# Weight quarters in the order 2, 0, 3, 1 in the routed tiles and the expert stage, expert loads unrolled on SyncE

### What is the reference?

```python
# expert stage: three shared experts, two experts of the batch's type, a gate
idx_a, idx_b = type_idx, type_idx + 1
out_a = einsum('bsf,bfd->bsd', relu(einsum('bsd,bdf->bsf', x, expert_wi[idx_a])), expert_wo[idx_a])
out_b = einsum('bsf,bfd->bsd', relu(einsum('bsd,bdf->bsf', x, expert_wi[idx_b])), expert_wo[idx_b])
expert_out = out_a * wa + out_b * wb
g = softmax(relu(concat([expert_out[:, 0], s0[:, 0], s1[:, 0], s2[:, 0]]) @ gate_w1) @ gate_w2)
z = expert_out * g[0] + s0 * g[1] + s1 * g[2] + s2 * g[3]

# routed stage: the top 2 of 8 experts for each token
top_v, top_i = top_k(softmax(einsum('bsh,eh->bse', z, Wr)), 2)
top_v = top_v / sum(top_v)
for e in range(8):
    w_e = sum(where(top_i == e, top_v, 0.0))
    h = gelu(einsum('bsh,mh->bsm', z, W1[e]) + b1[e])
    out = out + (einsum('bsm,hm->bsh', h, W2[e]) + b2[e]) * w_e
return x + out
```

### What was edited?

Where weights are split one quarter per unit, the order becomes 2, 0, 3, 1 (`TURN`) on ScalarE, and VectorE takes its two quarters in units 1 and 3 in place of 0 and 1. SyncE issues the loads in the same order in both stages, and its loop over batches is unrolled. GpSimd's queue in the routed stage is turned too: the two splits for the next tile stand ahead of the stores of the last tile, where before the stores stood ahead of them. The set for routed tile 0 keeps its old order, and no operation changes its size.

```diff
--- before.py
+++ after.py
@@ -59,6 +59,7 @@
 V_ROUTER, V_RBIAS, V_B2, V_GW2, V_WR, V_GV = 0, 32, 48, 50, 58, 74
 V_COLS = V_GV + TYPES * EXPERTS1
 ROUTED = CHOICES * SUBS
+TURN = (2, 0, 3, 1)
 CV = 8
 CW = DC * NECK + D
 
@@ -282,8 +283,8 @@
             sp.wait_ge(ids_in, 16)
             load_profiles(sp, 0)
 
-            def load_weights(src, w, first=False):
-                for q in range(QUARTERS):
+            def load_weights(src, w, first=False, order=range(QUARTERS)):
+                for q in order:
                     if not first:
                         sp.wait_ge(w_lo_done[q], w)
                     sp.dma_start(raw[:, q, :], src[:, q * QW:(q + 1) * QW]).then_inc(raw_in[q], 16)
@@ -300,15 +301,15 @@
             sp.dma_start(out[0:TOKENS, :].rearrange("(i p) d -> p i d", p=P), x1_tok).then_inc(x1_out, 16)
             sp.wait_ge(x1_out, 32)
             sp.dma_start(gw1_shared, gate_w1[:, DC:(1 + SHARED) * DC, :]).then_inc(gw1_in, 16)
-            with sp.Fori(0, BATCHES) as b:
+            for b in range(BATCHES):
                 kind = sp.value_load(ids_sb[0:1, bass.ds(b + BATCHES, 1)], min_val=0, max_val=TYPES - 1)
                 for k in range(2):
-                    load_weights(w_ex[bass.ds(kind + k, 1), :, :].rearrange("a p n -> p (a n)"), W_EX + 2 * b + k)
+                    load_weights(w_ex[bass.ds(kind + k, 1), :, :].rearrange("a p n -> p (a n)"), W_EX + 2 * b + k, order=TURN)
 
             def load_tile(t):
 
                 e = sp.value_load(te_sb[0:1, bass.ds(t, 1)], min_val=0, max_val=EXPERTS2 - 1)
-                for q in range(QUARTERS):
+                for q in (TURN if t else range(QUARTERS)):
                     sp.wait_ge(w_lo_done[q], W_MO + t)
                     sp.dma_start(raw[:, q, :], w_moe[bass.ds(e, 1), :, q * QW:(q + 1) * QW].rearrange("a p n -> p (a n)"))\
                       .then_inc(raw_in[q], 16)
@@ -471,7 +472,7 @@
                                            scale=type_w[:, bass.ds(s, 1), 0:1].rearrange("p a b -> p (a b)")).then_inc(ex_first_done, 1)
                         if not (last and k == 1):
 
-                            split_hi(W_EX + 2 * s + k + 1, 1 - k, u)
+                            split_hi(W_EX + 2 * s + k + 1, 1 - k, TURN[u])
                     if U == 3 and routes:
                         tops_exps(s - 2)
                     if U == 4 and routes:
@@ -518,7 +519,7 @@
                     if t < TILES - 1:
                         if u == 1:
                             tokens_hi(t + 1, 1 - slot)
-                        split_hi(W_MO + t + 1, 1 - slot, u)
+                        split_hi(W_MO + t + 1, 1 - slot, TURN[u])
 
             tokens_hi(0, 0)
             for q in range(2, QUARTERS):
@@ -802,8 +803,8 @@
                         gate_softmax(s - 1)
                     if U == 1 and gates:
                         experts_sum(s - 1)
-                    if experts and u < 2 and not (last and k == 1):
-                        split_lo(W_EX + 2 * s + k + 1, 1 - k, u)
+                    if experts and TURN[u] < 2 and not (last and k == 1):
+                        split_lo(W_EX + 2 * s + k + 1, 1 - k, TURN[u])
                     if U == 2 and routes:
                         take_logits(s - 2)
                         likeliest(s - 2, routes == 1)
@@ -897,8 +898,8 @@
                     dve.tensor_tensor(h_lo[:, u, :], bank[u][:, :], h_hi[:, u, :].bitcast(F32), ALU.subtract).then_inc(moe_lo, 1)
                     if u == 1 and t < TILES - 1:
                         tokens_lo(t + 1, 1 - slot)
-                    if u < 2 and t < TILES - 1:
-                        split_lo(W_MO + t + 1, 1 - slot, u)
+                    if TURN[u] < 2 and t < TILES - 1:
+                        split_lo(W_MO + t + 1, 1 - slot, TURN[u])
                     if u == 1 and t:
                         results(t - 1)
 
@@ -994,12 +995,13 @@
                         ap=xt[:, t % XT, u, D:D + 1].bitcast(U32), axis=0), in_=yt[:, t % 2, u, :], in_offset=None,
                         compute_op=ALU.add).then_inc(added[t % 2], 16)
 
-            split_set(W_MO + 1, 1)
             pool.wait_ge(x1_out, 32)
             for t in range(TILES):
-                add_results(t)
-                if t + 2 < TILES:
-                    split_set(W_MO + t + 2, t % 2)
+                if t + 1 < TILES:
+                    split_set(W_MO + t + 1, (t + 1) % 2)
+                if t:
+                    add_results(t - 1)
+            add_results(TILES - 1)
 
 
         @block.tensor
```

### Where does the old version spend its time?

The page is one execution under the profiler, slowest core; times in us unless marked ns, Lnnn a source line. Parts: engine busy times, 40 slices in busy tenths (PEclk is TensorE's granted clock), DMA queues, the critical chain, the costliest instruction groups (busy, mean ns, idle before and its releaser), DMA issues.

```text
span 1047.4 us, 15923 instructions
## 1 busy us (share of the span) xinstructions
PE 919.9 (88%) x5950; PEld 831.2 (79%) x5950; DVE 602.8 (58%) x933; ACT 501.4 (48%) x879; POOL 360.5 (34%) x196
## 2 busy tenths in 40 slices
PE   0478999999999999999999999935988989888895
PEld 0466777788888888889999999925988888888884
DVE  2586533332223232234698898853788777777872
ACT  2362422232242233234555555316877777777772
POOL 1463020010010001003345555342455666555555
PEclk9986999999999999999999999966999999999998
DMA  7124986030013002005545555126777777776662
GB/s 222 49 81 113 254 214 157 2 100 0 0 58 134 0 12 69 0 6 175 163 142 179 172 171 172 49 66 236 207 193 191 193 195 196 205 208 202 181 197 31
DMA packets 56045, 135.95 MB, mean 130 GB/s; under 512 B 9492, under 2 KB 26516, under 8 KB 55989
## 3 DMA queue, kind: packets, MB, share of 16 engines
q1 hardware_dynamic: 42242, 105.69, 32.4%
q0 software_dynamic: 12800, 28.50, 12.6%
q10 hardware_dynamic: 946, 1.03, 0.3%
HBM read 105.40 MB, written 29.79 MB: 129 GB/s over the span
## 4 chain that ended last, share of the span: by engine, by line
PE 50%; DVE 19%; POOL 9%; DMA 8%; issue 5%; ACT 5%; SPq 3%; POOLq 0%; ACTq 0%; DVEq 0%
PE bank L1010 15%; PE bank L1012 15%; PE bank L1011 15%; DVE w_lo L544 5%; POOL w_lo L936 5%; POOL out L993 3%; DMA big<-in_moe_b 3%; DVE big L735 2%; DMA raw<-in_w_moe 2%; DVE h_lo L550 2%; ACT w_hi L345 2%; DVE mix L735 2%; DMA cvec<-in_cond_v 2%; PE bank L1075 1%; DVE big L888 1%
## 5 line engine op out<-in xcount | busy, mean ns | idle before, releaser
L936 POOL TENSOR_TENSOR w_lo<-raw,w_hi 128x1024 fp32r<-128x1024 f32 x86 | 221.8, 2739 | 412.1 <-ACT w_hi L345 412.0
L550 DVE SCALAR_TENSOR_TENSOR h_lo<-bank,h_hi 128x512 fp32r<-128x512 f32 x192 | 132.0, 690 | 253.8 <-ACT h_hi L350 253.6
L350 ACT ACTIVATE h_hi<-bank 128x512 fp32r<-128x512 f32 x192 | 114.3, 597 | 328.0 <-PE bank L1012 266.8
L1010 PE MATMUL bank<-act_hi,w_hi 128*128 (+2 forms) x528 | 181.2, 343 | 37.8 <-DVE w_lo L561 37.5
L544 DVE TENSOR_TENSOR w_lo<-raw,w_hi 128x1024 fp32r<-128x1024 f32 x86 | 183.8, 2139 | 38.4 <-ACT w_hi L345 38.4
L345 ACT ACTIVATE w_hi<-raw 128x1024 fp32r<-128x1024 f32 x172 | 182.3, 1063 | 46.4 <-DMA raw<-in_w_moe 45.8
L1010 PE MATMUL bank<-h_hi,w_hi 128*128 128x256 f32 (+1 forms) x528 | 184.8, 350 | 6.2 <-DVE h_lo L566 3.7
L1011 PE MATMUL bank<-act_lo,w_hi 128*128 (+2 forms) x528 | 178.5, 338 | 0.0
L1012 PE MATMUL bank<-act_hi,w_lo 128*128 (+2 forms) x528 | 178.4, 338 | 0.0
L1011 PE MATMUL bank<-h_lo,w_hi 128*128 128x256 f32 (+1 forms) x528 | 177.6, 336 | 0.0
L1012 PE MATMUL bank<-h_hi,w_lo 128*128 128x256 f32 (+1 forms) x528 | 177.5, 336 | 0.0
(11 more groups left out here) (175 smaller groups left out, 1476.5 us busy)
## 6 DMA issues: line engine op xcount, KB each, us to landing
raw<-in_w_moe SPq DMA_DIRECT2D x92, 512.0 KB, 4.8
raw<-in_w_ex SPq DMA_DIRECT2D x64, 512.0 KB, 4.0
routed_x<-pad_rows POOLq DMA_DIRECT2D x2, 8385.0 KB, 43.4
raw<-in_w_sh SPq DMA_DIRECT2D x12, 512.0 KB, 4.4
big<-routed_x SPq DMA_DIRECT2D x22, 258.0 KB, 4.3
big<-in_moe_b SPq DMA_DIRECT2D x23, 128.0 KB, 4.4
big<-in_xT SPq DMA_DIRECT2D x4, 512.0 KB, 14.7
raw<-in_w_l SPq DMA_DIRECT2D x4, 512.0 KB, 14.9
```

Source lines behind the costliest of these rows:

```text
L350: act.activation(h_hi[:, u % RING, :], bank[u % RING][:, :], ACT.Relu).then_inc(hi, 1)
L550: dve.scalar_tensor_tensor(h_lo[:, u % RING, :], bank[u % RING][:, :], 0.0, h_hi[:, u % RING, :].bitcast(F32), ALU.max, ALU.subtract).then ...
L936: pool.tensor_tensor(w_lo[:, slot, c], raw[:, q, :], w_hi[:, slot, c].bitcast(F32), ALU.subtract)\
L1010: pe.matmul(out, a_hi, b_hi, start=start, stop=False, skip_group_check=True)
```

### How long did it take before?

| | before |
|---|---|
| median of 3 runs | 1047.69 us (1046.64 to 1048.77) |
| profiled execution | 1049.12 us, span 1047.4 us |
| TensorE matmul busy | 919.9 us (88%) |
| TensorE weight load busy | 831.2 us (79%) |
| VectorE busy | 602.8 us (58%) |
| ScalarE busy | 501.4 us (48%) |
| GpSimd busy | 360.5 us (34%) |
| granted TensorE clock, mean | 0.963 |

### Did it help?

Change in run time: +1.2%.

The changed kernel takes 1060.62 us (median of 4 runs, 1058.6 to 1061.9) where the kernel before takes 1047.95 us in the same session: a ratio of 1.0119, 95% interval 1.0106 to 1.0132, slower by 12.7 us. I had forecast 1021 us. The profiled execution has a span of 1058.8 us, 11.4 us more than before.

The account below looks back on a forecast made before the run. The prediction took a loop of waits, not an engine, to bound the routed stage; 1047.7 less 25 us there and 1 in the expert stage was given as 1021 us, range 1013 to 1035.

Parts of the forecast that it names:

- The old loop of the routed stage: Routed stage: GpSimd's stores, then its splits, SyncE's quarter 3 load and biases, ScalarE's gelu, next stores; two tiles 28.0 us.
- TensorE's own wait of 28.9 us for VectorE's hidden parts: Routed stage: TensorE's 37 waits set the end; all but 3 to 5 us comes back, about 25 us.
- The written sum, 1047.7 - 25 - 1: Whole kernel: time before, less about 25 us in the routed stage and 1 in the expert stage, given as 1021.
- the biases would be issued earlier by as much: Routed stage, SyncE: biases issued most of a tile earlier, so ScalarE's 22.0 us wait for them should nearly go.
- its way to the other side: Late split costs 16 us in expert stage, biases land as late as before (0 back): about 1063 us; slower 0.04.
- VectorE's late split: Expert stage: VectorE's split in unit 7, not unit 4; in the opposing case it delays hidden parts 2 us a step.
- the stores have slack behind the splits: Routed stage, GpSimd: the result stores (two of about 1.56 us) can move behind the splits, where they have slack.
- the expert stage gains 0 to 2 us: Expert stage: TensorE busy 26.6 of 27.5 us, so eight steps hold 7 us at most; 0 to 2 gained.
- the unrolled loop on SyncE is worth nothing: SyncE's load loop over batches: unrolling it was claimed to gain or cost nothing.

### Why was the prediction wrong?

The kernel became slower by 1.2% (1060.62 us against 1047.95), and 1021 us had been forecast. The main cause is in the expert stage: in the five steps in which GpSimd sends rows, its two weight splits stand behind the four sends and, with the new order, run without a gap between them. They hold a pair of VectorE operations of 128x16 elements for 5.2 us where it took 3.0 (0.26 in the first of the five), TensorE idles for 2.0 us at the gate's matmul behind it, and in most of these steps its clock then falls to the lower level. A step takes 30.25 us where it took 27.5. With nothing changed but the sends put between these two splits, the pair took 0.26 us, the step 26.84 us and the kernel 1039.98 us, 20.6 us less than with the change (16.7 us of it ahead of the routed stage, by the profiles).

- *The old loop of the routed stage, and that the new order opens it.* Right in the main. GpSimd's splits behind its stores, then the load of quarter 3 and the biases behind it, were the loop: two tiles took 28.0 us. After the change ScalarE's wait for raw weights is 5.9 us where it was 45.4, and VectorE's own splits in that stage (735 to 1030 us, 42 of each) take 51.9 us in all where they took 129.0, as they hardly meet GpSimd's any more; the forecast had expected the two to go on overlapping.
- *That TensorE's own wait of 28.9 us for VectorE's hidden parts is the price of the loop, and all but 3 to 5 us of it comes back.* It fell to 16.6 us and the stage got no shorter (332.8 us against 331.0), so it was not a term of the time by itself. Only when the loop was shortened as well (next step) did the stage gain: 24.3 us. That this is close to 25 is partly luck: the wait for hidden parts then all but went (1.9 us), and in its place TensorE stood 8.9 us for token rows, which the forecast did not have. The written sum, 1047.7 - 25 - 1, is also 1021.7 and not 1021.
- *That the biases would be issued earlier by as much, and their wait would nearly go.* This step failed, and with it the whole gain of 25 us. The biases stand in SyncE's queue behind the wait for the stores of three tiles back. Those stores now come behind GpSimd's splits and take about 8 us from issue to landing (8.11 us in the chain; median 8.8 us, where it was 4.5 before the change), which the forecast did not price. ScalarE's wait for biases rose from 22.0 to 70.4 us, and two tiles took 28.5 us where they took 28.0. With the two bias loads alone put ahead of that wait, two tiles took about 25.7 us, the routed stage 306.7 us and the kernel 1037.68 us, 22.9 us less than with the change. That is nearly the gain that was forecast for the order alone. The forecast named late biases in its way to the other side, and gave it too small a chance. That this other side came to 1063 us, near the 1060.62 measured, is half luck: its 16 us for the expert stage were put down to VectorE's late split, which did no harm.
- *That the stores have slack behind the splits.* Wrong: the token rows and biases wait for them to land, so each delay of a store is in the loop. In the trace of the changed kernel the results of one tile were ready at 833.37 us and the first store was issued at 835.56, behind a split.
- *That the expert stage gains 0 to 2 us.* Wrong in sign: 9.6 us were lost ahead of the routed stage. The forecast saw that VectorE was busy for 24.8 of 27.5 us there, but looked at its own queue (a split after the gate's mixing) and not at when GpSimd's splits would start. The late split did no harm: it stood in its place in the kernel of 1039.98 us. With the expert order alone the kernel took 1060.05 us against 1048.15; with the routed part alone, expert order as before, it took 1045.43 us.
- *That the unrolled loop on SyncE is worth nothing.* Borne out as far as it was seen: it was in the kernel of 1045.43 us, whose expert steps were as long as before (155.2 us against 155.1 for six of them together). It was not run by itself.

The way in which two engines hold each other here is in these rows: VectorE's `is_equal` reads two operands in SBUF and ended at 586.68 us, just after GpSimd's two splits (581.79 to 586.55 us, read with care, since GpSimd's spans are rough). Beside the next split (589.63 to 592.01 us) a VectorE subtraction of 128x512 with one of its operands in PSUM (the matmul's output memory) took its usual 0.68 us, and beside GpSimd's sends the `is_equal` pair took 0.26 us. The Trainium skill, page "SBUF — State Buffer", section "Who interferes with whom", says that a VectorE instruction with two SBUF inputs contends with a GpSimd instruction that reads SBUF, and that the port pair they share is an exclusive lock. The trace agrees (5.17 us beside the splits, 0.26 us beside the sends), and adds that two GpSimd instructions in a row held VectorE through both.

How the loss of a step divides: the idle time is 2.03 us, and the matmuls from 590.73 us on start 0.21 us apart in place of 0.12 for some 3.3 us, which is about 1.4 us more. The two add up to 3.4 us, the difference between this step and that of the run with the sends between (30.25 - 26.84). A step of the kernel with the biases first, whose expert stage is the same, agrees: there the wait was 1.81 us, the clock stayed at 1.00, and the step took 28.55 us where its neighbours took 30.2 to 30.3. So the wait costs about 1.7 us of the 3.4 (28.55 - 26.84) and the lower clock about as much. Left open is what decides whether the clock falls, since no run varied the wait by itself.

### What carries over to other kernels?

When an order is changed to make data ready earlier, look in each queue at what stands ahead of the work that it frees: two pieces that used to be parted by a short wait can become one long block, and a small operation of another engine that lived in the gap then waits for both. Before moving stores behind other work, list who waits for them to land, not only to be issued, and take small loads that need no such wait out from behind it. A loop of waits that is opened at one place closes at the next, so price the second longest loop too.

### What did the runs show of the hardware that was not expected?

- A VectorE operation with two SBUF operands that takes about 0.13 us by itself (two in 0.26 us) ended only after two GpSimd tensor_tensor operations of 2.4 us each without a gap (5.17 us for the two); a gap of 0.60 us between them was enough for it before (3.00 us).
- 2.03 us of idle time on TensorE, after a stretch of dense matmuls, was followed by some 3.3 us at the lower clock level, in the step read closely, and the granted clock was 0.94 in each of the four steps read (551 to 672 us). It stayed at 1.00 in the last step of that kernel with a wait of 1.89 us, and in one step of the kernel with the biases first with a wait of 1.81 us. In the kernel before, with waits under 1 us at the gate's matmuls, it stayed at 1.00. The Trainium skill, page "TensorE: Matmul & The Clock Gate", section "What's actually happening", names 1.2 and 2.4 GHz as the two levels that a gate sets by how busy TensorE has been; the matmuls' starts, 0.21 and 0.12 us apart, agree with two levels.
- The indirect stores that add 128 rows each to the output took 6.6 to 8.1 us from issue to landing in the two chains shown, while their issue kept GpSimd for 1.6 to 2.5 us. From 760 to 1000 us of the span their median was 8.8 us in the changed kernel and 4.5 us in the kernel before, with nearly the same traffic (195 and 197 GB/s). Why they land later is not shown.
